# Closing the last batch in another order, with 24 unused transposes on TensorE

## The edit

Five things change. TensorE no longer loads the five expert numbers in one place behind the rows of tile 1: the first is loaded in attention step 11, the others each ahead of the first product that needs them (tile 1's ahead of its down product, which comes after its gate and up products in high and low parts). The gate product of tile 1 goes ahead of the down product of tile 0. VectorE takes the statistics of the norm ahead of the product of tile 0, the bookkeeping of used tiles ahead of the two halves of the modulated rows, the low part of tile 1's up weights behind them, and the routing ahead of the output of tile 0; in step 10 of attention it reads the first index list before it splits a weight. ScalarE puts the normalization of the first two row groups ahead of the copy for tile 0's down product and that of the other two behind it, and the silu of tile 1 one place forward; GpSimd gathers tile 4 three places earlier. TensorE makes 24 transposes of the identity into a bank, in groups of 4, 10, 4 and 6, whose result nothing reads (the helper is the kernel's own).

```diff
--- before.py
+++ after.py
@@ -627,9 +627,9 @@
                 pool.wait_ge(o_by_row, HEADS * B)
                 gather_residual(1)
                 gather(3)
+                gather(4)
                 scatter(0)
                 gather_residual(2)
-                gather(4)
                 scatter(1)
                 gather_residual(3)
                 pool.wait_ge(zeros_stored, 32)
@@ -855,11 +855,12 @@
                 A(spark[:, :], ident[0:1, 0:1], ACT.Silu)
                 silu(0)
                 rows_hi(1, 1)
+                close_norm(B - 1, first_half)
                 evacuate_a(0)
+                close_norm(B - 1, second_half)
                 early_split((2, "gate"))
-                close_norm(B - 1)
+                silu(1)
                 early_split((2, "up"))
-                silu(1)
                 close_t(B - 1)
                 rows_hi(0, 2)
                 close_lg(B - 1)
@@ -1294,8 +1295,8 @@
                         if (b, s) == (B - 1, TABLE_AT):
                             full_tiles()
                         if (b, s) == (B - 1, FIRST_GATE + 1):
+                            read_list(0, 1, 1)
                             early_split((0, "gate"))
-                            read_list(0, 1, 1)
                         if (b, s) == (B - 1, FIRST_UP + 1):
                             early_split((0, "up"))
                         if s == first_row["rms"] and b == 0:
@@ -1311,21 +1312,21 @@
                 c = B - 1
                 close_x1(c, 0)
                 close_x1(c, 1)
+                close_stats(c)
                 product(0)
-                close_stats(c)
-                early_split((1, "up"))
+                close_nmr(c)
                 rows_lo(1, 1)
-                close_nmr(c)
+                used_tiles(EARLY - 1)
                 close_half_h2(c, 0)
                 close_half_h2(c, 1)
-                used_tiles(EARLY - 1)
+                early_split((1, "up"))
                 early_split((2, "gate"))
                 product(1)
                 early_split((2, "up"))
                 rows_lo(0, 2)
+                close_route(c)
                 wait(dve, row_pool, "xh", B - 1)
                 output(0, 0, 0)
-                close_route(c)
                 close_slot(c)
                 product(2)
                 other_tiles()
@@ -1575,6 +1576,16 @@
                     pe.wait_ge(exped, STEPS * b + s + 1)
                     T.matmul(O[hh % 2][0:DH + 1, :], va[b % 2][:, t, hh // HPG, :], prob[:, s % 2, :],
                              start=(t == 0), stop=(t == TPB - 1)).then_inc(pved, 1)
+
+                e_pe = {}
+
+                def load_expert(i):
+
+                    if i == 0:
+                        pe.wait_ge(first_table, 1)
+                    if i == 1:
+                        pe.wait_ge(early_table, 1)
+                    e_pe[i] = expert(mybir.EngineType.PE, i)
 
                 spare(X[2], 28)
                 for step in in_order[:before_attention]:
@@ -1627,6 +1638,8 @@
                             turn_o(b, 0)
                         if (b, s) == (B - 1, 10):
                             list_rows(1, B - 2)
+                        if (b, s) == (B - 1, 11):
+                            load_expert(0)
                         if close and s == CLOSE_T[b]:
                             close_t(b - 1)
                         for c, at_ in ROUTE[b]:
@@ -1696,6 +1709,7 @@
 
                 pe.wait_ge(normed, HEADS * c + HEADS - 1)
                 transpose_rows(0, 0, 0)
+                spare(X[1], 4)
                 turn_o(c, 1)
                 list_rows(EARLY - 1, B - 1)
                 gate(0, 0)
@@ -1703,13 +1717,15 @@
                 close_wo(c, 1, 1)
                 up(0, 0)
                 transpose_rows(0, 1, 1)
-                pe.wait_ge(w_loaded[2], 16 * E)
-                e_pe = [expert(mybir.EngineType.PE, i) for i in range(EARLY)]
+                spare(X[1], 10)
                 pe.wait_ge(o_live, 2 * c + 2)
                 transpose_a(0)
+                spare(X[1], 4)
+                gate(1, 1)
                 wait(pe, close_dve, "x1_1", c)
+                pe.wait_ge(w_loaded[2], 16 * E)
                 down(0, e_pe[0])
-                gate(1, 1)
+                spare(X[1], 6)
                 close_t(c)
                 transpose_rows(1, 0, 2)
                 up(1, 1)
@@ -1721,13 +1737,17 @@
                 close_prefix(c)
                 count(c)
                 transpose_rows(1, 1, 3)
+                load_expert(1)
                 down(1, e_pe[1])
+                load_expert(3)
                 full_gate(3)
                 transpose_a(2)
                 transpose_rows(2, 0, 4)
                 full_up(3)
+                load_expert(2)
                 down(2, e_pe[2])
                 list_rows(LATER, B)
+                load_expert(4)
                 full_gate(4)
                 transpose_a(3)
                 full_up(4)
```

## The program it belongs to

```python
h = _layernorm(x) * (1 + ca) + sa
x = x + ga * _L0_attn_ref(h, ...)          # softmax attention, 4 heads of 64, 2 key groups, then out @ Wo.T
h = _layernorm(x) * (1 + cb) + sb
routing_indices = argmax(h @ router_w)     # one of 8 experts for each row
for e in range(8):
    y = (silu(h @ gate_w[e]) * (h @ up_w[e])) @ down_w[e]
    out = out + where(routing_indices == e, y, 0)
x = x + gb * out
```

## The kernel as it stood

| what | before |
|---|---|
| median of three runs | 365.73 us (364.89 to 367.41) |
| the profiled execution's own time | 366.97 us |
| its span in the profile | 364.9 us |
| TensorE busy | 315.7 us (87%) |
| VectorE busy | 241.5 us (66%) |
| ScalarE busy | 196.7 us (54%) |
| GpSimd busy | 147.6 us (40%) |
| mean granted TensorE clock | 0.968 of full speed |

### One profiled run, no edit

How to read it: one execution, slowest core, us unless ns; L and a number is a source line. 1 busy time by engine, 2 the same in 40 slices (tenths; PEclk the granted TensorE clock), 3 DMA queues, 4 the chain that set the end, 5 groups by cost and what they waited for, 6 DMA issues and landing times.

```text
span 364.9 us, 5407 instructions
## 1 busy us (share of the span) xinstructions
PE 315.7 (87%) x1523; PEld 219.7 (60%) x1524; DVE 241.5 (66%) x561; ACT 196.7 (54%) x364; POOL 147.6 (40%) x125
## 2 busy tenths in 40 slices
PE   3888867979989799899998885899999999999990
PEld 1565434644566346565464444765688888888870
DVE  5695754855376456585557787488687877887740
ACT  1766646367646755655435724623475675567610
POOL 5106550153426460014101125133766777676641
PEclk9999999989999899999999989699999999999996
DMA  6715452794550309413102412312333233332320
GB/s 210 281 48 173 109 209 99 267 382 175 147 184 4 101 29 291 151 48 107 53 3 72 144 43 89 101 40 63 101 103 91 79 106 87 106 106 73 86 74 0
DMA packets 28906, 42.26 MB, mean 116 GB/s; under 512 B 3113, under 2 KB 20525, under 8 KB 28884
## 3 DMA queue, kind: packets, MB, share of 16 engines
q1 hardware_dynamic: 23220, 30.05, 24.9%
q0 software_dynamic: 4048, 11.15, 10.5%
q10 hardware_dynamic: 1616, 0.80, 0.7%
HBM read 33.18 MB, written 11.82 MB: 123 GB/s over the span
## 4 chain that ended last, share of the span: by engine, by line
PE 67%; DVE 11%; ACT 11%; issue 7%; POOL 1%; POOLq 0%; DVEq 0%; ACTq 0%
PE bank L1652 16%; PE bank L1576 12%; PE bank L1677 11%; PE bank L1370 6%; PE bank L1451 4%; PE bank L1563 3%; PE bank L1564 3%; PE bank L1670 3%; ACT qa L736 3%; PE bank L1504 2%; PE bank L1408 2%; ACT prob L845 2%; ACT w_down L724 1%; PE bank L1644 1%; PE bank L1383 1%
## 5 line engine op out<-in xcount | busy, mean ns | idle before, releaser
L1576 PE MATMUL bank<-prob,va 128*65 128x512 f32 x128 | 68.9, 623 | 13.5 <-ACT prob L845 13.4
L999 DVE TENSOR_REDUCE neg_max<-bank 128x1 f32<-128x512 f32 x64 | 41.2, 686 | 21.0 <-PE bank L1451 20.5
L1563 PE MATMUL bank<-qa,ka 128*128 128x512 f32 x64 | 51.0, 796 | 0.4 <-DVE qb L993 0.3
L845 ACT ACTIVATE prob<-bank 128x512 f32<-128x512 f32 x64 | 37.6, 592 | 21.4 <-PE bank L1564 21.1
L1677 PE MATMUL bank<-w_down,o_row 128*128 x184 | 45.6, 393 | 2.2 <-ACT o_row L670 2.2
L610 POOL DMA_INDIRECT out_dram<-mod_a,idx x23 | 31.3, 1361 | 39.4 <-DVE mod_a L1230 37.8
L1677 PEld LDWEIGHTS bank<-w_down,o_row 128*128 128x128 f32 x184 | 35.7, 196 | 9.6 <-issue 4.2
L665 ACT ACTIVATE prob<-bank 128x512 f32<-128x512 f32 x23 | 13.8, 599 | 46.9 <-PE bank L1652 39.7
L595 POOL DMA_INDIRECT va<-h_d,idx x23 | 28.6, 1245 | 18.9 <-DVE idx L1159 12.4
L1576 PEld LDWEIGHTS bank<-prob,va 128*65 128x65 f32 x128 | 15.4, 143 | 23.4 <-issue 10.5
L1564 PE MATMUL bank<-qb,kb 68*128 68x512 f32 x64 | 25.9, 405 | 0.0
(11 more groups left out here) (242 smaller groups left out, 744.6 us busy)
## 6 DMA issues: line engine op xcount, KB each, us to landing
w_gate<-L_ffn_gate_w_dram SPq DMA_DIRECT2D x8, 512.0 KB, 8.0
w_up<-L_ffn_up_w_dram SPq DMA_DIRECT2D x8, 512.0 KB, 8.9
w_down<-L_ffn_down_w_dram SPq DMA_DIRECT2D x8, 512.0 KB, 7.8
xh_d<-w_down SPq DMA_DIRECT2D x4, 512.0 KB, 5.2
x<-xh_d SPq DMA_DIRECT2D x4, 512.0 KB, 6.3
res_d<-mod_d SPq DMA_DIRECT2D x1, 2048.0 KB
res_d<-x SPq DMA_DIRECT2D x4, 512.0 KB, 3.0
h_d<-crow SPq DMA_DIRECT2D x4, 512.0 KB, 3.3
```

Of the source, the lines that this page charges most:

```text
L845: A(prob[:, s % 2, :], ST[s % 2][:, :], ACT.Exp, scale=SCALE).then_inc(exped, 1)
L999: V.tensor_reduce(neg_max[:, i:i + 1], X[2 + i % 2][:, :], AX.X, ALU.max, negate=True).then_inc(prep_dve.sem, 1)
L1563: T.matmul(ST[s % 2][:, :], ka[b % 2][:, hh // HPG, c], qa[b % 2][:, hh, :], start=True, stop=False)
L1576: T.matmul(O[hh % 2][0:DH + 1, :], va[b % 2][:, t, hh // HPG, :], prob[:, s % 2, :], start=(t == 0), stop=(t == TPB - 1)).then_inc(pved, 1)
```

## Expected

The prediction took TensorE to bound the steady loop and VectorE to become the limit in the last batch's close. Its sum was 365.7 - 2.9 + 0.2, about 363 us; it predicted 362.9 us, range 360.3 to 365.2 us.

## Timing with the edit

The edit saved 0.68% of the run time.

| what | before | after |
|---|---|---|
| median, 17 runs each, taken together | 367.15 us (364.89 to 369.55) | 364.37 us (362.49 to 365.02) |
| ratio after to before | | 0.9932, 95% interval 0.9912 to 0.9953 |
| span of the profiled execution | 364.9 us | 362.3 us |
| TensorE busy in it | 315.7 us | 316.1 us |
| VectorE busy in it | 241.5 us | 241.4 us |

The change makes the kernel 0.7% faster. By this ratio that is 2.5 us of 365.7, where 2.8 were forecast; the two medians lie 2.8 us apart. TensorE and VectorE have no less to do; the time comes out of waits.

A forecast was written before the change was run, and what follows sets the result against it.

The forecast's parts named there:

- The steady loop only starts earlier: Steady loop of the tiles: bound by TensorE and unchanged, so the time moves by as much as the loop starts earlier.
- The limit moves from TensorE to VectorE: Close of the last batch: TensorE could gain up to 5.7 us, but VectorE's splits before tile 2's gate product become the limit.
- VectorE done 2.9 us earlier, by keeping 1.6 of 4.5 us of its waits: Close of the last batch, before tile 2's gate product: VectorE keeps an estimated 1.6 us of waiting, so finishes 2.9 us earlier.
- TensorE's loads as the root of VectorE's waits: Close of the last batch: TensorE's 3.82 us idle at five expert loads stood behind VectorE's waits of 0.60 and 3.92 us.
- Four loads left on TensorE cost 0.2 us net: Later on TensorE: four loads remain at 0.76 us each, mostly hidden by queued matmuls; 0.2 us net, 3.0 us if all exposed.
- Reading the first index list earlier shortens nothing: VectorE's earlier index list: no time gained, because VectorE has the same work there.
- The 24 transposes fall into waits: TensorE's 24 added transposes: they fall into waits; no cost was entered in the sum.

## Afterwards

### Why the prediction was right about the time, and where its steps missed

**Main cause.** The kernel is faster because VectorE no longer waits in the close of the last batch: from its first residual to the last split that tile 2's products need, it took 18.60 us before and 13.84 after, with waits of 5.89 and 1.18 us. Two things bring this about: the new orders, and the end of TensorE's stall and of the low clock behind it. In single traces the new orders alone (VectorE's, ScalarE's and GpSimd's, with tile 1's gate product ahead of tile 0's down product) shortened the stretch by 1.19 us, the moved loads alone by 2.89, both without the added transposes by 4.10, and the whole change by 4.76. With the orders in, transposes or moved loads each do nearly all that is left: the stretch took 14.31 us with the transposes and unmoved loads, 14.50 with moved loads and no transposes. The kernel does not keep all of this. With the loads moved alone its ratio was 0.9992: in the trace, 1.53 us went to tile 2's products at a low clock, 0.53 us to the load ahead of tile 4's gate product, and 1.61 us to tile 0's products at a low clock. With the orders alone it was 0.9933. Which of the two is worth more to the whole kernel is therefore not settled: the ratios favour the orders, the stretch favours the loads.

**The steady loop only starts earlier: held.** From VectorE's product of tile 4 to the end, the kernel before, the kernel after and all six variants took 107.98 to 108.06 us.

**The limit moves from TensorE to VectorE: held.** TensorE gained its stall of 3.82 us and 1.8 us on tile 0's down product, yet VectorE's split of tile 2's rows still released tile 2's gate product, after 0.70 us of TensorE waiting.

**VectorE done 2.9 us earlier, by keeping 1.6 of 4.5 us of its waits: mis-sized.** The waits were 5.89 us, because I left out 1.37 us, where VectorE loads an expert number and waits for nothing the profile shows. In the new order this load stands behind a split of 1.22 us and no wait shows. Of all waits 1.18 us remain. The reciprocal deviation also came sooner: GpSimd's operation took 1.04 us instead of 1.97. The term measured 4.76 us, not 2.9. The Trainium skill, in "Perfetto Trace Analysis" under "Sequencer Loop", says that an engine instruction is pushed into a queue to wait there, while a control instruction is carried out by the sequencer. The trace agrees: the split with 1.37 us of idle time ahead of it in the kernel before has none in the kernel after.

**TensorE's loads as the root of VectorE's waits: held for the waits, not for the time.** I read the 3.82 us without a releaser as what VectorE's waits hung on. With the loads moved alone, its wait of 3.92 us fell to 1.23, but the kernel took 366.32 us, ratio 0.9992. Nor did the loads have to move once the rest was in: with them put back in one place behind ten transposes, the stall was 1.72 us and the kernel took 364.12 us, ratio 0.9925 against 0.9932.

**Four loads left on TensorE cost 0.2 us net: mis-sized.** It was 0.54 us, at the load of tile 4's expert ahead of its gate product; with the loads in one place that cost was gone.

**Reading the first index list earlier shortens nothing: wrong, it costs time.** VectorE's work is the same, as I said, but TensorE comes out of attention 3.2 us sooner (its second output projection starts at 213.36, not 216.60 us), waits 2.27 and 0.81 us for the last heads, the clock in 220 to 225 us falls to 0.77, and tile 0's gate product takes 2.91 instead of 1.64 us. Counted from VectorE's last normalized heads, its first residual comes 1.47 us later. With the list read late again the kernel took 362.37 us, ratio 0.9878; with the list early and the waits filled with transposes, 361.99 us, ratio 0.9878.

**The 24 transposes fall into waits: held.** They also keep the clock: without them tile 0's down product took 3.04 instead of 1.95 us, and the stretch of VectorE 0.66 us more.

So it was luck that the sum came out close (2.8 us forecast, 2.5 measured): a gain taken 1.9 us too small met a loss of 1.5 us that I had left out and 0.3 us that I had sized too small.

**Open.** The clock does not fall alike in every execution. The kernels with the loads alone and with the orders alone had the same waits of TensorE, 0.53 and 1.25 us, ahead of tile 0's gate product; the clock in 220 to 225 us was 0.66 in one and 1.00 in the other. How often each kernel pays was not measured; only the medians speak for that. Which of the single moves within the new orders counts most, tile 1's gate product and GpSimd's earlier gather of tile 4 among them, was not tried.

### What to carry to other kernels

When a stretch is full of waits, follow the one engine whose work must all be done before the next stage, and count its waits, those without a releaser too; a stall of another engine is worth only what that engine waits for. Work that makes TensorE arrive early at a wait can cost time, through the clock of the product behind it: look at what runs first after the wait. What a register load costs depends on what is queued ahead of it: on VectorE one showed no wait behind a split of 1.22 us, and 1.37 us of idle time behind operations of about 0.17 us.

### What the runs showed of the hardware

- A low clock can be free or dear by its place. With the first index list read late again it fell to 0.66 in 210 to 215 us, in the kernel before to 0.67, and VectorE hid it; in the kernel after it fell to 0.77 in 220 to 225 us and cost 1.47 us. The Trainium skill, in "TensorE: Matmul & The Clock Gate" under "Part 1: The HAM clock gate (the "warmup" mystery)", says that an idle array is clocked at half its rate, that activity releases it, and that the window behind this runs freely and does not start afresh with the kernel. The trace agrees with the two rates: tile 0's down product took 3.78 us where the granted clock was 0.50, the lower level of 1.2 GHz, and the next tile's, of the same shape, 1.89 us at 1.00; that the same waits were followed by a low clock in one execution and not in another fits the last point.
- GpSimd's power of 128x4 values took 1.97 us in the two kernels where VectorE's split of 128x1024 ran beside it, and 1.04 us in the six where its product of 128x512 did.
- Five register loads stalled TensorE for 3.82 and 3.91 us without added transposes ahead of them, and for 1.72 us behind ten transposes that took 1.25 us.
